# Four decoder layers in one kernel: values blocks and weight splits moved to earlier places of the plan

## The chip, the cores and the metric

One Trainium2 chip, 8 NeuronCores on two dies. The batch of 8 is spread one element to a core; the cores share nothing and all read the same weights from HBM. The metric is the device time in microseconds of the slowest core, as the median of several executions. Lower is better.

## The reference

Four cross-attention layers run one after another on x (112 x 512 for each batch element) with a context of 375 x 512. L0 and L3 are latent layers: keys and values come from the context and x together (487 rows), 16 heads of 32. L1 has two cross-attentions of 16 heads of 128 (plus one bias row in keys and values). L2 has 16 heads of 32. Each layer ends in an MLP of 512 to 2048 to 512, with a residual add and a norm between the parts:

```python
kv = (h @ kv_w + kv_b).reshape(b, p + k_len, NH, DH, 2)                 # L0, L3: h = concat(ctx, x)
attn = softmax(where(mask, einsum('bkhd,bnhd->bhkn', q, kmat) / DH, -inf))
out = rmsnorm(attn @ v @ out_w + out_b + residual, postnorm_w)
out = gelu(out @ mlp_w1 + mlp_b1) @ mlp_w2 + mlp_b2 + residual
x = x + cross_attention(layer_norm(x), ctx)                             # L1, twice (16 heads of 128)
x = x + gelu(layer_norm(x) @ w_fc1 + b_fc1) @ w_fc2 + b_fc2             # L1, L2
```

All of it is float32. The keys, values, out and second-MLP products use each operand as a high and a low part (fp32r), three matmuls for one product.

## The kernel before, in words

**The plan.** `make_plan` (L95) writes one list, PLAN, of 670 items such as `("keys", g, c)`. Every engine walks this same list in its own loop and does its share of each item it knows, in that order; semaphores link the shares. So an item's place in the list sets its place in the queues of TensorE (PE), ScalarE (ACT), VectorE (DVE) and GpSimd (POOL) together. `g` counts groups of 512 feature columns: group 0 is L0, 1 to 4 L1's first attention, 5 to 8 its second, 9 is L2, 10 is L3. Each group has four chunks `c` of 128 columns.

**The items.** `("split", unit, piece)`: ACT copies half a weight unit to its high part (L749), then DVE subtracts to get the low part (L889). `keys` (12 matmuls of 376 or 488 columns, L555 to L557) writes one chunk of K; ACT and DVE evict it (L750, L890). `values` (12 matmuls of 512 columns, the same lines) makes the V rows of 128 context positions for a whole group; ACT evicts it (L749). A group needs 3 values blocks, or 4 in a latent layer. `query` (L602, 32 records) makes the queries from the transposed normed rows hT; ACT adds the bias, and DVE splits it ("other queries": chunks 1 to 3). `scores` (L618), DVE's row minimum (L959 or L962), `exps` on ACT (L808), `norm` on DVE (L970, L974), `turn` (transposes, L630; ACT evicts, L749), `pv` (L643 or L651), `attended` (ACT L750, DVE L890), `out` (L555 to L557 into the bank O_B). In groups 0, 9 and 10 a chunk has four heads of 32, done as two pairs, `(g, c, 0)` and `(g, c, 1)`.

**Boundaries.** `boundary(i, between, behind)` (L184) puts `add` (DVE L997), `layernorm` (DVE L1005 to L1017, one step on POOL, L541), the items of `between`, warming matmuls, `turn_h` (four transposes, L672, evicted by ACT and DVE into hT, L750 and L1037), warming matmuls, the items of `behind`, `resid` (DVE L991, POOL's DMA). Warming matmuls (`WARM`, L86; L562) multiply the identity into a free bank; a count of 4 makes 8 records.

**The attention loops.** `head_attention` (L135) is for L1: for each chunk scores(c+1), turn(c), exps and norm(c+1), keys of the next group, out(c-1), pv(c), attended(c), and around them splits of coming units and values of the next group; in chunk 3 also the next group's first scores. `keys_ahead` and `values_ahead` tell how many blocks of the next group are done already. Groups 4 and 8, the last of their attention, have no query and no values of a next group in their chunks. `wide_attention` (L121) is for groups 0, 9 and 10; `fillers[n]` are the items that stand in its n-th pair. `mlp(m, behind)` (L169) runs four units u: split w2, fc1(u), fc2(u-1).

**Weights.** A unit is 1 MB, 512 columns of one matrix. SP loads units in the order in which the plan first names them, in two DMAs each (L507), into 12 slots. `place_units` (L277) gives a unit a slot for its low part (over the raw one) and, at its split, a slot for its high part. SP waits until the last reader of the slot's previous owner is done, and everything behind it on SP waits too; ACT waits likewise for the high slot. An MLP's first matrix and the queries' are used as they arrive, unsplit.

The edited places are in `make_plan`: the calls at L206 to L224, `head_attention`, `mlp`, and `WARM`; the rest (`split_item`, the `SPLIT` kinds, two lines in the loops of ACT and DVE) makes it possible to give ACT's and DVE's halves of a split different places.

Of the kernel before, what the change touches and what calls it, by code (L numbers as in the profile page):

```python
# [80 lines left out]
for _n, _k in VECTORS:  # L81
# [1 line left out]
    NV += _k  # L83


WARM = {("start", 0): 34, ("norm", 7): 12, **{("norm", i): 4 for i in (0, 1, 2, 3, 4)}, **{("h", i): 3 for i in range(8)},  # L86
        ("turn", 9, 0): 2, ("turn", 9, 1): 2, ("turn", 9, 2): 1, ("turn", 10, 0): 1, ("turn", 10, 1): 1, ("scores", 9): 3}


# [5 lines left out]
def make_plan():  # L95

    plan = []

    def put(*items):
        plan.extend(items)  # L110

    def both(unit):
        return [("split", unit, piece) for piece in (0, 1)]

    def split(unit, pieces=(0, 1)):
        put(*[("split", unit, i) for i in pieces])

    def pair(kind, g, n):
        return [(kind, g, n // 2, n % 2)] if 0 <= n < 2 * GC else []

    def wide_attention(g, fillers, between=()):  # L121

        for n in range(2 * GC):
            c = n // 2
            put(*pair("turn", g, n))
            if ("turn", g, n) in WARM:
                put(("warm", "turn", g, n))
            put(*pair("norm", g, n + 1), *pair("scores", g, n + 3), *pair("exps", g, n + 2), *fillers[n])
            if n % 2 == 1:
                if c > 0:  # L130
                    put(("out", g, c - 1))
                put(("pv", g, c), ("attended", g, c))
        put(*between, ("out", g, GC - 1))

    def head_attention(g, unit_ahead, between=(), keys_ahead=0, values_ahead=0):  # L135

        more = g + 1 in OF[g].groups
        for c in range(GC):
            if c < GC - 1:
                put(("scores", g, c + 1))  # L140
            put(("turn", g, c))
            if c < GC - 1:
                put(("exps", g, c + 1), ("norm", g, c + 1))
            if c == 0 and g - 1 in OF[g].groups:
                split(("v", g + 1), (1,))
            if c == GC - 1 and unit_ahead:
                split(unit_ahead, (1,))
            if c + keys_ahead < GC and ("keys", g + 1, c) not in between:
                put(("keys", g + 1, c + keys_ahead))
            if c > 0:  # L150
                put(("out", g, c - 1))
            put(("pv", g, c), ("attended", g, c))
            if c < 2:
                split(("o", g), (c,))
            if c == 2 and unit_ahead:
                split(unit_ahead, (0,))
            if more:
                if c == 2:
                    put(("query", g + 1), ("other queries", g + 1))
                if c == 3:  # L160
                    put(("scores", g + 1, 0), ("exps", g + 1, 0), ("norm", g + 1, 0))
                    split(("v", g + 2), (0,))
                if c + (c == 2) + values_ahead < 3 or (c == 3 and values_ahead == 0):
                    put(("values", g + 1, min(c, 2) + values_ahead))
            elif c == 3 and OF.get(g + 2) and OF[g + 2].kind == "bias":
                split(("v", g + 2))
        put(*between, ("out", g, GC - 1))

    def mlp(m, behind):  # L169

        for u in range(MU):
            put(("load", ("w1", m, u)))
            if u > 0:
                split(("w2", m, u))
            put(("fc1", m, u))
            if u == 0:
                split(("w2", m, u))
            if u > 0:
                put(("fc2", m, u - 1))
        for u in behind:  # L180
            split(u)
        put(("fc2", m, MU - 1))

    def boundary(i, between=(), behind=()):  # L184

        put(("add", i), ("layernorm", i), *between, ("warm", "norm", i), ("turn_h", i), ("warm", "h", i), *behind, ("resid", i + 1))

    def first_scores(g):

        return [("scores", g, 0), ("other queries", g), ("exps", g, 0), ("norm", g, 0)]  # L190

    put(("warm", "start", 0))

    split(("ctx", 0))
    put(("x_split", 0))
    split(("k", 0), range(pieces_of(("k", 0))))
    put(("prepare",), ("load", ("q", 0)))
    put(("keys", 0, 0), ("mask",), ("keys", 0, 1), ("query", 0))
    v_0, k_1, o_0, v_1 = both(("v", 0)), both(("k", 1)), both(("o", 0)), both(("v", 1))
    put(*pair("scores", 0, 0), v_0[0], *pair("exps", 0, 0), ("keys", 0, 2), v_0[1])  # L200
    put(*pair("scores", 0, 1), ("other queries", 0), *pair("exps", 0, 1), *pair("norm", 0, 0), ("other masks",), ("values", 0, 0))
    put(*pair("scores", 0, 2), ("values", 0, 1), ("resid", 0))
    wide_attention(0, [[("values", 0, 2), k_1[0]], [k_1[1], ("values", 0, 3)], [o_0[0], ("keys", 0, 3)], [o_0[1], ("keys", 1, 0)],
                       [v_1[0], ("keys", 1, 1)], [v_1[1], ("keys", 1, 2)], [("keys", 1, 3)], [("values", 1, 0)]], [("values", 1, 1)])
    boundary(0, [("values", 1, 2)])
    mlp(0, [("k", 2)])  # L206
    boundary(1, [("keys", 2, 0)], [*both(("v", 2)), ("query", 1), *first_scores(1), ("values", 2, 0)])

    head_attention(1, ("k", 3), (), 1, 1)
    for g in (2, 3):  # L210
        head_attention(g, ("k", g + 2))
    head_attention(4, ("k", 6), [("values", 5, 0)])
    boundary(2, [("values", 5, 1)], [("query", 5), *first_scores(5), ("values", 5, 2)])
    for g in (5, 6, 7):
        head_attention(g, ("k", g + 2))
    head_attention(8, None, [("keys", 9, 3)])
    boundary(3, [("values", 9, 0)])
    mlp(1, [("o", 9)])
    boundary(4, [("values", 9, 1)], [("query", 9)])
    v_10, o_10 = both(("v", 10)), both(("o", 10))  # L220
    put(*pair("scores", 9, 0), *pair("exps", 9, 0), ("other queries", 9), ("values", 9, 2), *pair("norm", 9, 0))
    put(*pair("scores", 9, 1), *pair("exps", 9, 1), ("warm", "scores", 9), *pair("scores", 9, 2))
    wide_attention(9, [[v_10[0]], [], [v_10[1]], [], [], [("values", 10, 0)], [], []], [("values", 10, 1)])
    boundary(5, [("values", 10, 2)])  # L224
    mlp(2, [("k", 10)])

    boundary(6, [], [("x_split", 1), ("query", 10), ("keys", 10, 0), ("keys", 10, 1)])
    put(*pair("scores", 10, 0), *pair("exps", 10, 0), ("other queries", 10), ("keys", 10, 2), *pair("norm", 10, 0))
    put(*pair("scores", 10, 1), *pair("exps", 10, 1), ("values", 10, 3), *pair("scores", 10, 2))
    wide_attention(10, [[o_10[0]], [("keys", 10, 3)], [o_10[1]], [], [], [], [], []])  # L230
    boundary(7)
    mlp(3, [])
    put(("add", 8))
    return plan


PLAN = make_plan()

NTH, _seen = {}, {}
# [11 lines left out]


READS = ("keys", "values", "query", "out", "fc1", "fc2")

UNITS, SPLITS, SPLIT_AT, LAST_READ = [], [], {}, {}
for _item in PLAN:
    _u = _item[1] if _item[0] in ("split", "load") else unit_of(_item) if _item[0] in READS else None
    if _u is not None and _u not in UNITS:
        UNITS.append(_u)
    if _item[0] == "split" and _u not in SPLITS:  # L260
        SPLIT_AT[_u] = sum(pieces_of(u) for u in SPLITS)
        SPLITS.append(_u)
    if _item[0] in READS:
        LAST_READ[_u] = _item
# [2 lines left out]

FIRST = {}
for _i, _item in enumerate(PLAN):
    _u = _item[1] if _item[0] in ("split", "load") else unit_of(_item) if _item[0] in READS else None  # L270
    if _u is not None:
        FIRST.setdefault(_u, _i)
DONE = {_u: PLAN.index(LAST_READ[_u]) if LAST_READ[_u] else PLAN.index(("split", _u, 1)) for _u in UNITS}
AHEAD = 6


def place_units():  # L277
# [2 lines left out]

    home, high = {}, {}
    idle, taken, owner, nth = list(range(SLOTS)), {}, [None] * SLOTS, 0
    splits = {PLAN.index(("split", u, 0)): u for u in SPLITS if u[0] != "ctx"}

    def enough(at, spare, following):
        soon = {u: list(slots) for u, slots in taken.items()}
# [16 lines left out]
    for at in range(len(PLAN)):  # L303
        for u in [u for u in taken if DONE[u] < at]:
            idle += taken.pop(u)
        while nth < len(UNITS) and idle and (FIRST[UNITS[nth]] <= at or enough(at, len(idle) - 1 - (at in splits), nth + 1)):
            u, slot = UNITS[nth], idle.pop(0)
# [4 lines left out]
        if at in splits:  # L312
            u, slot = splits[at], idle.pop(0)
# [49 lines left out]
def program(nc, ctx_d, xt_d, x_d, w_d, vec_d, rows_d, value_rows_d, mask_int_d, mask_bool_d, out_d):  # L363
    with ExitStack() as st:
# [10 lines left out]
        ctx = sb("ctx", [P, 2, KC, LX], F32R)  # L375
# [366 lines left out]
        def _(act):  # L742
# [111 lines left out]
            act.wait_ge(const, 5)  # L854
            load_table(ACT.Exp)
            for item in PLAN:
                if item[0] == "split":
                    split(item, *item[1:])
                elif item[0] == "x_split":
                    x_split_hi(item, *item[1:])  # L860
# [25 lines left out]
        def _(dve):  # L886
# [165 lines left out]
            dve.memset(mask_i[0:LQ, LP:LX], 0.0).then_inc(mask_clear, 1)  # L1052
            dve.memset(mask_i[0:LQ, LC:LP], MASKED).then_inc(mask_clear, 1)
            for item in PLAN:
                if item[0] == "split":
                    split(item, *item[1:])
                elif item[0] == "prepare":
                    prepare(item)
# [107 lines left out]
```

## Time and profile before

| | |
|---|---|
| median of 3 runs | 523.1 us (522.83 to 523.39) |
| the profiled execution | 523.27 us |
| its span on the slowest core (2) | 521.3 us (the others 517.4 to 521.1) |
| PE matmul busy | 500.8 us, 96%, 3424 records |
| PE weight load busy | 433.7 us, 83% |
| DVE busy | 310.1 us, 59% |
| ACT busy | 294.0 us, 56% |
| DMA | 84.2 MB, mean 162 GB/s |
| chain that ended last | PE 72%, issue 15%, DVE 6%, ACT 3%, DMA 2% |

The span runs from the first to the last instruction of a core; the time of an execution has some 2 us more around it. Matmuls are pipelined and their ends are modelled, so that consecutive ones overlap in the timeline: distances are best read from start to start. A number in brackets behind a timeline row is the idle time of its engine before it, and the work that ended it. Windows give, for each stretch, the length and then each engine's busy time.

### The profile page before, as it was taken

The numbers are of one execution on the slowest core, as the hardware profiler recorded it, in microseconds if no ns is written. First come the engines' busy times: TensorE is split into PE (matmuls) and PEld (weight loads), VectorE is DVE, ScalarE is ACT, GpSimd is POOL, SyncE is SP. The second block draws the span as 40 slices with busy tenths as digits, with TensorE's granted clock in tenths as the row PEclk, the third lists the DMA queues.
The fourth block names the chain that finished last, engine by engine and source line by source line (L and its number), as shares of the span: only waits on it lengthen the run. The fifth ranks groups of instructions, "written<-read, shape, count | busy, mean of one in ns | idle before, by whom it ended". The sixth has DMA issues, their size and how long they took to land.

```text
span 521.3 us, 9212 instructions; the slowest of 8 cores (517.4 to 521.3 us)
## 1 busy us (share of the span) xinstructions
PE 500.8 (96%) x3424; PEld 433.7 (83%) x3424; DVE 310.1 (59%) x684; ACT 294.0 (56%) x640; POOL 17.2 (3%) x38
## 2 busy tenths in 40 slices
PE   7899999999989999999999999999999999999897
PEld 7767789888969999988989989898876697876785
DVE  2486834766575656755564656637668365388372
ACT  2358745564465646745565655646458465279371
POOL 2000000010000000010000000000000000000000
PEclk9899999999999999999999999999999999999999
DMA  7998247991420725473080734768990069920000
GB/s 183 280 257 321 88 152 202 294 291 68 153 90 1 234 90 176 150 213 128 1 288 35 220 105 157 248 180 248 332 311 16 9 186 302 334 94 2 2 1 18
DMA packets 24394, 84.21 MB, mean 162 GB/s; under 512 B 3040, under 2 KB 3824, under 8 KB 24352
## 3 DMA queue, kind: packets, MB, share of 16 engines
q1 hardware_dynamic: 22848, 80.70, 49.6%
q0 software_dynamic: 1216, 2.55, 2.0%
q8 instruction: 29, 0.48, 0.4%
q10 hardware_dynamic: 288, 0.37, 0.3%
q14 instruction: 13, 0.11, 0.1%
HBM read 83.37 MB, written 0.23 MB: 160 GB/s over the span
## 4 chain that ended last, share of the span: by engine, by line
PE 72%; issue 15%; DVE 6%; ACT 3%; DMA 2%; POOL 1%; SPq 0%; POOLq 0%; ACTq 0%
PE bank L555 15%; PE bank L557 14%; PE bank L556 14%; PE bank L684 8%; PE bank L602 6%; PE bank L618 5%; PE bank L630 4%; DVE wsp L889 3%; PE bank L643 3%; DMA raw<-weights 2%; ACT wsp L749 2%; PE bank L562 1%; PE bank L651 1%; PE bank L672 1%; ACT prob L808 1%
## 5 line engine op out<-in xcount | busy, mean ns | idle before, releaser
L889 DVE TENSOR_TENSOR wsp<-raw,wsp 128x1024 fp32r<-128x1024 f32 (+1 forms) x100 | 118.0, 1202 | 38.1 <-ACT wsp L749 37.9
L749 ACT ACTIVATE wsp<-raw 128x1024 fp32r<-128x1024 f32 (+1 forms) x100 | 101.2, 1040 | 13.6 <-PE bank L557 12.7
L555 PE MATMUL bank<-ctx,wsp 128*128 128x376 f32 (+1 forms) x176 | 64.5, 366 | 3.7 <-DVE wsp L889 3.7
L556 PE MATMUL bank<-ctx,wsp 128*128 128x376 f32 (+1 forms) x176 | 60.9, 346 | 0.0
L557 PE MATMUL bank<-ctx,wsp 128*128 128x376 f32 (+1 forms) x176 | 60.8, 346 | 0.0
L684 PEld LDWEIGHTS bank<-hT,raw 128*128 128x128 f32 x512 | 58.7, 192 | 0.8
L684 PE MATMUL bank<-hT,raw 128*128 128x112 f32 x512 | 58.9, 275 | 0.0
L555 PE MATMUL bank<-wsp,ctx 128*128 128x512 f32 (+3 forms) x140 | 57.5, 411 | 0.8 <-DVE wsp L889 0.8
L557 PE MATMUL bank<-wsp,ctx 128*128 128x512 f32 (+3 forms) x140 | 55.2, 395 | 0.0
L556 PE MATMUL bank<-wsp,ctx 128*128 128x512 f32 (+3 forms) x140 | 55.0, 393 | 0.0
L749 ACT ACTIVATE V<-bank 128x512 f32<-128x512 f32 (+3 forms) x35 | 20.9, 597 | 47.0 <-PE bank L557 47.0
L618 PE MATMUL bank<-K,Q 32*112 32x488 f32 (+2 forms) x240 | 45.9, 374 | 1.1 <-issue 0.8
L602 PE MATMUL bank<-hT,raw 128*128 128x112 f32 x352 | 41.0, 275 | 0.0
L602 PEld LDWEIGHTS bank<-hT,raw 128*128 128x128 f32 x352 | 40.3, 192 | 0.1
L555 PEld LDWEIGHTS bank<-ctx,wsp 128*128 128x128 f32 x176 | 33.5, 190 | 7.3 <-issue 6.2
L630 PE MATMUL bank<-ident,prob 112*128 112x112 f32 (+3 forms) x272 | 36.5, 263 | 3.0 <-DVE prob L974 2.1
L630 PEld LDWEIGHTS bank<-ident,prob 112*128 112x128 f32 (+3 forms) x272 | 29.4, 142 | 9.4 <-issue 6.0
L890 DVE SCALAR_TENSOR_TENSOR K<-bank,vec,K 128x375 fp32r<-128x375 f32 (+2 forms) x44 | 27.5, 625 | 15.0 <-ACT K L750 15.0
L618 PEld LDWEIGHTS bank<-K,Q 32*112 32x112 f32 (+1 forms) x240 | 27.9, 172 | 9.9 <-issue 3.0
L808 ACT ACTIVATE prob<-prob,low 112x488 f32<-112x488 f32 (+1 forms) x48 | 31.8, 672 | 7.6 <-DVE low L962 7.6
L557 PEld LDWEIGHTS bank<-ctx,wsp 128*128 128x128 f32 x176 | 33.6, 191 | 1.2
L556 PEld LDWEIGHTS bank<-ctx,wsp 128*128 128x128 f32 x176 | 33.6, 191 | 1.0
(96 smaller groups left out, 767.5 us busy)
## 6 DMA issues: line engine op xcount, KB each, us to landing
raw<-weights SPq DMA_DIRECT2D x150, 512.0 KB, 7.9
brow<-bias_rows POOLq DMA_DIRECT2D x9, 224.0 KB, 7.0
raw<-weights SPq DMA_DIRECT2D x4, 256.0 KB, 11.7
raw<-ctx_t SPq DMA_DIRECT2D x2, 375.0 KB, 8.2
hT<-x_t ACTq DMA_DIRECT2D x1, 224.0 KB, 6.0
x<-x_rows POOLq DMA_DIRECT2D x1, 224.0 KB, 12.2
out<-x SPq DMA_DIRECT2D x1, 224.0 KB, 2.3
mask_i<-mask_int POOLq DMA_DIRECT2D x1, 164.1 KB, 10.6
```

Of the source, the lines that this page charges most:

```text
L555: pe.matmul(out, lhs(HI), rhs(HI), start=start, stop=False)
L556: pe.matmul(out, lhs(HI), rhs(LO), start=False, stop=False)
L557: return pe.matmul(out, lhs(LO), rhs(HI), start=False, stop=stop)
L602: last = pe.matmul(half_bank((T_B, Q_B), c), w[:, k, c * P:(c + 1) * P], hT[:, k, :], start=k == H_ORDER[0], stop=k == H_ORDER[-1])
L618: last = pe.matmul(S_B[S_USERS.index(user) % 2][0:LQ, 0:L.cols], Q[r, a, c * LQ:(c + 1) * LQ], K[r, slot, b, 0:L.cols], start=(a, b) == (H ...
L630: last = pe.transpose((T_B, Q_B)[n][0:m, t * LQ:(t + 1) * LQ], prob[0:LQ, score_row(g, SCORE[g, c] + j), t0:t0 + m], ident[0:LQ, 0:LQ])
L643: last = pe.matmul(PV_B[:, 0:LQ], V[0:m, g % 2, t, c * P:(c + 1) * P], PT[0:m, CHUNK[g, c] % 2, t * LQ:(t + 1) * LQ], start=t == 0, stop=t ...
L684: last = pe.matmul(b[:, c * LQ:(c + 1) * LQ], w[:, k, c * P:(c + 1) * P], hT[:, k, :], start=k == H_ORDER[0], stop=k == H_ORDER[-1])
L749: return act.activation(dst, src, ACT.Copy, scale=scale)
L808: act.activation(row, src, ACT.Exp, bias=low[0:LQ, n % 8:n % 8 + 1], scale=-1.0, accum_out=den[0:LQ, n % 8:n % 8 + 1]).then_inc(s_exp, 1)
L889: return dve.tensor_tensor(dst, src, hi.bitcast(F32), ALU.subtract)
L890: return dve.scalar_tensor_tensor(dst, src, bias, hi.bitcast(F32), ALU.add, ALU.subtract)
```

## The change

It moves three kinds of items and drops some warming matmuls.

- The first MLP: the splits of k2 come behind fc1(0,2) and those of v2 behind fc1(0,3); before, k2's stood behind fc2(0,2) and v2's behind turn_h(1).
- Boundary 1: values(2,0) stands beside keys(2,0), ahead of turn_h(1); values(2,1) directly behind turn_h(1); values(2,2) behind group 1's first scores, where values(2,0) was. Group 1's chunks hold no values block (two before).
- In groups 4 and 8 the second split of the o unit stands behind norm(c = 3), where it stood behind attended(c = 1).
- Boundary 3 has values(9,1) behind turn_h(3). Boundary 4 has ACT's half of v10's splits (`split hi`) and values(9,2) ahead of turn_h(4), and DVE's half (`split lo`) behind it. values(10,0) stands in L2's scores phase, where values(9,2) was. The attention of L2 holds none of the v10 splits and no values(10,0).
- The warming matmuls ahead of and behind turn_h(1), and those behind turn_h(3), are gone.
- By the changed order, k2 comes before w1(0,3) and w2(0,3) on SP's queue, and v10 before q9; most units get other slots.

```diff
-WARM = {("start", 0): 34, ("norm", 7): 12, **{("norm", i): 4 for i in (0, 1, 2, 3, 4)}, **{("h", i): 3 for i in range(8)},
+WARM = {("start", 0): 34, ("norm", 7): 12, **{("norm", i): 4 for i in (0, 2, 3, 4)}, **{("h", i): 3 for i in range(8) if i not in (1, 3)},
...
+    def halves(kind, unit):
+
+        return [("split " + kind, unit, piece) for piece in (0, 1)]
...
             if c < GC - 1:
                 put(("exps", g, c + 1), ("norm", g, c + 1))
+            if c == 2 and not more:
+                split(("o", g), (1,))
...
             put(("pv", g, c), ("attended", g, c))
-            if c < 2:
+            if c < 1 + more:
                 split(("o", g), (c,))
...
-    def mlp(m, behind):
+    def mlp(m, behind, spread={}):
...
             if u == 0:
                 split(("w2", m, u))
+            for unit in spread.get(u, ()):
+                split(unit)
             if u > 0:
                 put(("fc2", m, u - 1))
...
-    mlp(0, [("k", 2)])
-    boundary(1, [("keys", 2, 0)], [*both(("v", 2)), ("query", 1), *first_scores(1), ("values", 2, 0)])
-
-    head_attention(1, ("k", 3), (), 1, 1)
+    mlp(0, [], {2: [("k", 2)], 3: [("v", 2)]})
+    boundary(1, [("keys", 2, 0), ("values", 2, 0)], [("values", 2, 1), ("query", 1), *first_scores(1), ("values", 2, 2)])
+
+    head_attention(1, ("k", 3), (), 1, 3)
...
-    boundary(3, [("values", 9, 0)])
+    boundary(3, [("values", 9, 0)], [("values", 9, 1)])
     mlp(1, [("o", 9)])
-    boundary(4, [("values", 9, 1)], [("query", 9)])
-    v_10, o_10 = both(("v", 10)), both(("o", 10))
-    put(*pair("scores", 9, 0), *pair("exps", 9, 0), ("other queries", 9), ("values", 9, 2), *pair("norm", 9, 0))
+    boundary(4, [*halves("hi", ("v", 10)), ("values", 9, 2)], [*halves("lo", ("v", 10)), ("query", 9)])
+    o_10 = both(("o", 10))
+    put(*pair("scores", 9, 0), *pair("exps", 9, 0), ("other queries", 9), ("values", 10, 0), *pair("norm", 9, 0))
     put(*pair("scores", 9, 1), *pair("exps", 9, 1), ("warm", "scores", 9), *pair("scores", 9, 2))
-    wide_attention(9, [[v_10[0]], [], [v_10[1]], [], [], [("values", 10, 0)], [], []], [("values", 10, 1)])
+    wide_attention(9, [[], [], [], [], [], [], [], []], [("values", 10, 1)])
...
+SPLIT = ("split", "split hi", "split lo")
...
+def split_item(unit, piece):
+
+    return ("split", unit, piece) if ("split", unit, piece) in PLAN else ("split hi", unit, piece)
...
             for item in PLAN:
-                if item[0] == "split":
+                if item[0] in ("split", "split hi"):
                     split(item, *item[1:])
...
             for item in PLAN:
-                if item[0] == "split":
+                if item[0] in ("split", "split lo"):
                     split(item, *item[1:])
```

## Rows read from the trace of the kernel before

**Rows 1.** the head of the page, and the busy time of the engines
```profile
span 521.3 us, 9212 instructions; the slowest of 8 cores (517.4 to 521.3 us)
...
PE 500.8 (96%) x3424; PEld 433.7 (83%) x3424; DVE 310.1 (59%) x684; ACT 294.0 (56%) x640; POOL 17.2 (3%) x38
```

**Rows 2.** windows at the start: length, busy per engine, PEclk, DMA share, GB/s
```profile
11.42:15.16 3.74, 0.00 (x1) 0.03 (x1) 2.32 (x4) 2.77 (x5) 2.10 (x4) 1.00 1.04 377
15.46:18.87 3.41, 3.41 (x10) 2.81 (x9) 1.88 (x8) 0.72 (x2) 0.00 (x0) 0.50 1.00 151
```

**Rows 3.** windows around boundary 1, beside the query of boundary 2 (230.90)
```profile
111.77:113.60 1.83, 1.05 (x9) 0.86 (x8) 1.07 (x6) 0.66 (x2) 1.20 (x2) 1.00 0.93 166
114.04:114.73 0.69, 0.69 (x9) 0.69 (x8) 0.58 (x3) 0.68 (x3) 0.63 (x2) 1.00 1.01 214
114.73:118.66 3.93, 3.72 (x34) 3.54 (x32) 2.98 (x5) 2.74 (x6) 0.00 (x0) 1.00 0.99 371
230.90:234.39 3.49, 3.49 (x34) 3.49 (x33) 0.71 (x3) 0.70 (x3) 0.00 (x0) 1.00 0.95 368
119.27:122.04 2.77, 2.77 (x14) 2.24 (x13) 2.44 (x10) 0.67 (x2) 0.00 (x0) 1.00 0.20 69
125.51:128.37 2.86, 2.86 (x16) 2.32 (x14) 2.15 (x4) 1.57 (x3) 0.00 (x0) 1.00 0.01 3
```

**Rows 4.** timeline of PE, boundary 1 and the end of group 1: start, length
```profile
113.60 0.60 PE L672 MATMUL bank<-ident,prob 112*128 112x112 f32 x4 [0.79 <-DVE prob L1017]
...
118.66 0.77 PE L618 MATMUL bank<-K,Q 128*112 128x376 f32 x3 [0.21 <-DVE Q L889]
...
146.89 0.46 PE L555 MATMUL bank<-wsp,O 128*112 128x512 f32 x1 [1.08 <-DVE O L890]
```

**Rows 5.** timeline of DVE, end of the first MLP and boundary 1
```profile
108.22 2.36 DVE L889 TENSOR_TENSOR wsp<-raw,wsp 128x1024 fp32r<-128x1024 f32 x2 [1.77 <-ACT wsp L749]
110.50 0.68 DVE L997 TENSOR_TENSOR x<-bank,xb 112x512 f32<-112x512 f32 x1
...
113.00 0.55 DVE L1017 TENSOR_SCALAR prob<-x,moments,rstd 112x512 f32<-112x512 f32 x1 [0.69 <-POOL rstd L541]
...
115.81 2.36 DVE L889 TENSOR_TENSOR wsp<-raw,wsp 128x1024 fp32r<-128x1024 f32 x2 [0.86 <-ACT wsp L749]
```

**Rows 6.** DMA issues of the page: count, KB each, us to landing
```profile
raw<-weights SPq DMA_DIRECT2D x150, 512.0 KB, 7.9
```

**Rows 7.** timeline of PE, ends of groups 4 and 8
```profile
218.92 0.48 PE L630 MATMUL bank<-ident,prob 112*128 112x112 f32 x3 [0.31 <-DVE prob L974]
...
336.87 0.48 PE L630 MATMUL bank<-ident,prob 112*128 112x112 f32 x3 [0.34 <-DVE prob L974]
337.63 0.45 PE L555 MATMUL bank<-wsp,O 128*112 128x512 f32 x1 [0.28 <-DVE O L890]
```

**Rows 8.** timeline of DVE, end of group 8
```profile
333.69 1.23 DVE L889 TENSOR_TENSOR wsp<-raw,wsp 128x1024 fp32r<-128x1024 f32 x1 [0.46 <-ACT wsp L749]
...
337.16 0.33 DVE L890 SCALAR_TENSOR_TENSOR O<-bank,vec,O 128x112 fp32r<-128x112 f32 x1
```

**Rows 9.** windows: a block in L2's attention, that attention, and L3's
```profile
400.55:403.42 2.87, 2.87 (x16) 2.32 (x15) 1.34 (x7) 1.90 (x7) 0.00 (x0) 1.00 0.00 0
387.18:408.60 21.42, 19.77 (x206) 14.65 (x205) 14.69 (x50) 16.61 (x48) 0.00 (x0) 1.00 0.19 61
462.54:487.50 24.96, 23.15 (x251) 16.59 (x251) 18.01 (x52) 21.28 (x50) 0.00 (x0) 1.00 0.13 44
```

**Rows 10.** timeline of PE in L2's attention
```profile
391.42 0.79 PE L651 MATMUL bank<-turned,V 128*32 128x112 f32 x24 [0.38 <-issue]
...
406.45 0.81 PE L630 MATMUL bank<-ident,prob 112*128 112x112 f32 x6 [0.72 <-DVE prob L974]
```

**Rows 11.** timeline of ACT in L2's attention
```profile
389.59 1.05 ACT L749 ACTIVATE wsp<-raw 128x1024 fp32r<-128x1024 f32 x1
...
394.95 1.05 ACT L749 ACTIVATE wsp<-raw 128x1024 fp32r<-128x1024 f32 x1
```

More of the change, by code:

```diff
@@ L253 @@
 READS = ("keys", "values", "query", "out", "fc1", "fc2")
+SPLIT = ("split", "split hi", "split lo")
+def split_item(unit, piece):
+    return ("split", unit, piece) if ("split", unit, piece) in PLAN else ("split hi", unit, piece)
 UNITS, SPLITS, SPLIT_AT, LAST_READ = [], [], {}, {}
 for _item in PLAN:
-    _u = _item[1] if _item[0] in ("split", "load") else unit_of(_item) if _item[0] in READS else None
+    _u = _item[1] if _item[0] in (*SPLIT, "load") else unit_of(_item) if _item[0] in READS else None
     if _u is not None and _u not in UNITS:
         UNITS.append(_u)
-    if _item[0] == "split" and _u not in SPLITS:
+    if _item[0] in SPLIT and _u not in SPLITS:
         SPLIT_AT[_u] = sum(pieces_of(u) for u in SPLITS)
@@ L269 @@
 for _i, _item in enumerate(PLAN):
-    _u = _item[1] if _item[0] in ("split", "load") else unit_of(_item) if _item[0] in READS else None
+    _u = _item[1] if _item[0] in (*SPLIT, "load") else unit_of(_item) if _item[0] in READS else None
     if _u is not None:
         FIRST.setdefault(_u, _i)
-DONE = {_u: PLAN.index(LAST_READ[_u]) if LAST_READ[_u] else PLAN.index(("split", _u, 1)) for _u in UNITS}
+DONE = {_u: PLAN.index(LAST_READ[_u]) if LAST_READ[_u] else PLAN.index(split_item(_u, 1)) for _u in UNITS}
 AHEAD = 6
@@ L282, in place_units @@
     idle, taken, owner, nth = list(range(SLOTS)), {}, [None] * SLOTS, 0
-    splits = {PLAN.index(("split", u, 0)): u for u in SPLITS if u[0] != "ctx"}
+    splits = {PLAN.index(split_item(u, 0)): u for u in SPLITS if u[0] != "ctx"}
     def enough(at, spare, following):
```

## The prediction

> **What bounds the kernel now.** I read the cores first: core 2 sets the time, 3.9 us longer than the shortest core. The busy shares come next: TensorE has work for 500.8 of the 521.3 us [rows 1]. It runs one list of items in program order, so the time is the sum of the start-to-start distances in that list: an item's own matmuls, plus whatever it waits. The windows at the start show why core 2 is the slow one: TensorE stood idle from 11.42 to 15.16 us, and then for 3.41 us it ran at a granted clock of 0.50, the 1.2 GHz level, where everything later is at 1.00, the 2.4 GHz level [rows 2]. The first eleven units and all items up to the first MLP are the same in the new plan, so that loss stays and cancels. What the change can move is therefore (a) waits of TensorE, (b) dummy matmuls that stand in its list, (c) the price of a block where it stands. A sum of start-to-start distances is worked out below at each place that the diff touches.
>
> An idle gap costs more than its printed length: the query before L1's first scores takes 3.93 us to the next start with a printed wait of 0.21, the same query in front of L1's second attention 3.49 with none [rows 3, 4]. So 0.44 was lost, 0.23 more than printed (matmuls that follow each other without a wait overlap).
>
> **Boundary 1 (L0 to L1).** After keys(2,0), TensorE runs warming matmuls (8 records) and then waits 0.79 for the normalised row: 1.83 us together. After turn_h(1) come 6 more, 0.69 us; then the query with its late scores, 3.93 against 3.49 [rows 3, 4]. The new plan has values(2,0) in the first hole, values(2,1) in the second, and v2 is already split, so that the scores no longer wait for DVE's Q behind the two splits at 115.81 [rows 5]. Is the first hole closed? values(2,0) starts at 111.77 and takes 2.77 [rows 3], so turn_h starts at 114.54. The normalised row comes from DVE: add at 110.50, last step at 113.00 for 0.55 [rows 5], thus 113.55 even if nothing moved; the k2 splits that kept DVE until 110.58 also leave that place, and the add may start some 0.65 sooner. So TensorE is late by at least 1.0 us rather than the row, and the wait is gone. Gain: 1.83 + 0.69 + 0.44 = 2.96. The two values blocks cost 2.77 each here, against 2.86 where they stood among small items [rows 3]: 0.18 more. **Together 3.14.**
>
> The splits of k2 and v2 go into the first MLP, behind fc1(2) and fc1(3). Both engines have idle stretches there, like the 1.77 us of DVE ahead of the k2 splits; a pair takes 2.36 on DVE [rows 5] and 2.0 on ACT. By my count DVE ends w2's last split some 0.6 us later, at 104.8, and needs to be free at 105.4 for the gelus. I take 0, with bounds of 0 and 0.6 lost. K2's weights now come ahead of w1(0,3) on SP's queue; a half lands a median 7.9 us after issue [rows 6], and both slots are free when keys(1,3) is done, 27 us before the first use. For v10, which goes ahead of q9 on that queue, about 19 us lie between issue and first use, and q9 keeps 20. POOL's queue is untouched. DMA: 0.
>
> **Group 1 without its fillers.** Its chunks shrink to scores, turn, keys, out, pv, one split, exactly as groups 4 and 8 run now. Group 4 shows no wait in its first three chunks and one of 0.31 before its last turn, which in group 1 stands behind a whole query (3.5 us). The wait at the end of group 1, 1.08 for DVE's attended block [rows 4], hangs on the query's own outputs and the k3 splits, and stays. Taken at 0; by groups 4 and 8 as the worst rows it is at most 0.54 for each of three chunks, 1.6.
>
> **Groups 4 and 8.** The second o-split moves behind the last norm. In group 4 the row maximum of chunk 3 no longer queues behind the split on DVE, and turn(4,3)'s wait of 0.31 goes, with 0.23 of overlap: 0.54 [rows 7]. In group 8 there are two waits, 0.34 at the turn and 0.28 at out(8,2) [rows 7]. Here something is late next: DVE would do norm(8,3) at about 334.5 (its 0.73 us wait was for ACT), then the split of 1.23 once ACT has its half (about 335.4 to 336.6), then the keys' low half, then attended(8,2), which ended at 337.49 before [rows 8] and ends near 337.4 now. TensorE's wait moves from the turn to out(8,2), which starts when it did, give or take: gain 0.1, bounds +0.5 and -0.3. **Together 0.64.**
>
> **Boundary 3 to the end of L2.** The warming matmuls behind turn_h(3), 6 records, leave (0.69, as [rows 3]), values(9,1) enters: +2.77. At boundary 4 values(9,2) takes the place of values(9,1), and in the scores phase values(10,0) that of values(9,2): 0 both. ACT's v10 halves (1.05 each) fall behind its table load, before the values' eviction, in an idle stretch; DVE's two (2.36) between its turn_h, which ends near 377.4, and the first Q at 379.6, so that Q is late by 0.1 and the scores at 380.9 are not. 0. In the attention of L2, values(10,0) leaves the place between turn(9,2,1) and out(9,1): from 400.55 to 403.42 in the old list, -2.87 [rows 9].
>
> Is that filler needed there? It covered the softmax chain: turn(9,3,1) at 406.45 waits 0.72 even with it [rows 10]. But the two v10 splits leave ACT and DVE in the same stretch. At 389.59 ACT began a split of 1.05 between an exponential and the eviction of turn(9,0,1), and at 394.95 the next [rows 11]; DVE's 1.22 followed each. I went through the list with the old durations: ACT evicts turn(9,0,1) by 390.5 instead of 391.3, pv(9,0) starts near 391.0, turn(9,1,0) at 391.75, turn(9,1,1) at 393.5, turn(9,2,1) near 398.4, 1.5 us sooner than its 399.96. From there: out(9,1) at 399.0; pv(9,2) waits for ACT's turned block until 400.2 (a new wait of some 0.35); attended(9,2) comes behind ACT's exponentials, then norm(9,3,1) on DVE; turn(9,3,1) near 402.6 with a wait of some 0.85. values(10,1), at 408.60 before, starts near 404.75: 3.85 sooner, which is 2.87 + 1.5 - 0.5. Net of the part: -0.69 + 2.77 - 3.85 = **-1.77**. Bounds: if the chain did not come sooner at all, values(10,1) would stay at 408.60 and the part would cost 2.1; if every wait of the stretch went (21.42 less 19.77 of work is 1.65 [rows 9], of which 0.38 and 0.72 are the largest [rows 10], and some 0.8 of overlap with them), it would gain 3.2. I take the value near the gainful end, since the splits are 2.1 us of the engine that evicts every turn, and the row of 389.59 stands exactly ahead of the wait.
>
> **Sum.** 3.14 + 0.64 + 1.77 = 5.55, say 5.5. The profiled execution took 523.27 with a span of 521.3; the median is 523.1. So 523.1 - 5.5 = 517.6, with a span near 515.8.
>
> **Rivals.** (1) *The softmax chain of L2 holds.* For it: the 0.72 wait despite the filler. Against: the splits in front of the first waits. Then only 3.14 + 0.64 - 2.1 = 1.7 is gained: 521.4. Half of it gives 519.5.
> (2) *Group 1 turns bound by ACT and DVE.* Up to 1.6 given back: 519.2. Against: group 4's three quiet chunks.
> (3) *Slower: the clock falls in L2's attention.* Where the filler stood, TensorE would have only transposes and narrow matmuls and short waits for 17 us, and the dummy matmuls kept at the turns might not hold the 2.4 GHz level. At 1.2 GHz work takes up to twice as long, so a low stretch of 3.4 us costs 1.7; all 17 us, 8.5: 526.1. It decides the sign once more than 11 us are low. For it: a fall is possible in this kernel, after an idle of 3.74 us [rows 2]. Against: the new idles are under 1 us each, the stretch of 21.4 us in L2 with its 1.65 us of waits and that of L3, with 1.8 us of them and no filler in its second half, are at 1.00 throughout [rows 9].
> The Trainium skill (TensorE: Matmul & The Clock Gate, "A second HAM failure mode: psum-queue depth-cycling") describes frequent short idles between groups of matmuls as a cause of a clock that swings between its levels; by it the time would be that of rival 3, and by the row of L3 it stays as forecast. The trace so far shows no such swing.
> (4) *The change doesn't do what it says*: a slot or a split is late and the moved values block waits at a boundary. A values block that waits for its split there holds turn_h and with it everything; 1.2 us for each DVE half, at three places, gives 521 or so.
>
> **Numbers.** Forecast with its own spread (516.4 to 518.8): 0.70. Rival 1, whole or half: 0.13. Rival 2: 0.07. Rival 3: 0.05. Rival 4: 0.05. The range goes from 516.2 (all waits of L2 gone, group 8's end) to 520.8, which leaves out rival 3 and the worst of 1 and 4. A measurement of this kernel tells about 0.2%, 1 us, from no change. Rival 1 whole is still 1.7 below 523.1, so faster is 0.90; 0.04 within; 0.06 slower.
>
> **What would show it.** In the new profile: no wait at turn_h(1) and none at the first scores of group 1; values(2,1) and values(9,1) directly behind turn_h(1) and turn_h(3); no wait at turn(4,3); in group 8 none at the turn and a longer one at out(8,2); from the first L2 turn to values(10,1) about 17.6 us instead of 21.4, with the last wait under 1 us; granted clock 1.00 there. Wrong would be: waits of TensorE in group 1's chunks, a wait over 2 us in L2's second half, a clock below 1.00 after the first 20 us, or a wait for wsp at a boundary.

## The result and the profile after

The changed kernel took 516.9 us in the median of three executions (516.66 to 517.14) against 523.1 for the kernel before (522.83 to 523.39): 6.2 us less, a ratio of 0.988 (95% interval 0.9862 to 0.9898). A fourth execution of each, at 537.81 and 539.55 us, is left out, since in some executions cores of one die are granted a lower clock, and in the experiments below cores 0 to 3 are in every one (0.81 in stretches, whatever the kernel), so that cores 4 to 7 alone are read there. The forecast was 517.6, in a range of 516.2 to 520.8. The profiled execution took 516.9 us, with a span of 514.9 on core 2.

The head of the page of the changed kernel and its TensorE row, to be held against [rows 1]:

```profile
span 514.9 us, 9173 instructions; the slowest of 8 cores (512.0 to 514.9 us)
...
PE 497.1 (97%) x3404; PEld 430.9 (84%) x3404; DVE 309.0 (60%) x684; ACT 293.2 (57%) x640; POOL 17.2 (3%) x38
```

20 matmul records are gone, the warming ones, and the span is 6.4 us shorter. Not all of that belongs to the plan. The windows of the start on core 2 (as [rows 2]):

```profile
11.44:14.32 2.88, 0.01 (x2) 0.04 (x1) 2.23 (x4) 2.88 (x6) 2.11 (x4) 1.00 1.03 408
15.46:18.87 3.41, 3.41 (x10) 2.76 (x10) 0.89 (x6) 0.24 (x1) 0.00 (x0) 0.51 0.98 267
```

The same idle and the same fall of the granted clock stand there, but the idle, which is a wait for the first split weights, is 0.86 us shorter in this execution. To keep the start out, I measure **the length of TensorE's list**: from the start of the first fc1 to the modelled end of the last matmul. One row of the source view gives nearly all of it, the start of the first and of the last fc1 record. Before, then after:

```profile
L684 PE MATMUL bank<-hT,raw x512: 257/275/275, 84.1 to 512.0; 128*128 128x112 f32 x171
```
```profile
L698 PE MATMUL bank<-hT,raw x512: 257/275/275, 83.3 to 505.6; 128*128 128x112 f32 x171
```

That is 427.9 against 422.3. From the unrounded starts and with the last fc2 it is 433.7 against 428.2, on every core to 0.1: **5.5 us**, the sum that was forecast.

Boundary 1 in the timeline of TensorE (a row of each block is shown; against [rows 3, 4]):

```profile
110.91 0.40 PE L569 MATMUL bank<-wsp,ctx 128*128 128x512 f32 x1
...
113.69 0.55 PE L686 MATMUL bank<-ident,prob 112*128 112x112 f32 x4
114.01 0.47 PE L569 MATMUL bank<-wsp,ctx 128*128 128x512 f32 x1
...
116.87 3.72 PE L616 MATMUL bank<-hT,raw 128*128 128x112 f32 x32
120.36 0.75 PE L632 MATMUL bank<-K,Q 128*112 128x376 f32 x3
```

None of these rows has a wait in brackets any more. values(2,0) runs from 110.91, turn_h follows it without a gap, values(2,1) follows that, and from the query to the first scores it is 3.49 us, the distance of the query at boundary 2 [rows 3]. The end of group 1 kept its wait of 1.08.

The ends of groups 4 and 8 on TensorE, and DVE in group 8 (against [rows 7, 8]):

```profile
214.56 0.45 PE L644 MATMUL bank<-ident,prob 112*128 112x112 f32 x3
```
```profile
331.36 0.82 PE L657 MATMUL bank<-prob,V 128*128 128x112 f32 x6
332.02 0.45 PE L644 MATMUL bank<-ident,prob 112*128 112x112 f32 x3
333.12 0.45 PE L569 MATMUL bank<-wsp,O 128*112 128x512 f32 x1 [0.65 <-DVE O L904]
```
```profile
330.98 1.23 DVE L903 TENSOR_TENSOR wsp<-raw,wsp 128x1024 fp32r<-128x1024 f32 x1 [0.33 <-ACT wsp L763]
332.12 0.60 DVE L904 SCALAR_TENSOR_TENSOR K<-bank,vec,K 128x376 fp32r<-128x376 f32 x1
332.64 0.33 DVE L904 SCALAR_TENSOR_TENSOR O<-bank,vec,O 128x112 fp32r<-128x112 f32 x1
```

The last turns of the two groups wait no longer. In group 8 the wait went one item on: out(8,2) now waits 0.65 for DVE's attended block, which stands behind the split and the keys: 0.65 in place of 0.34 and 0.28.

L2's attention from its first turn to values(10,1), the item behind turn(9,2,1), and the two remaining waits (against [rows 9, 10]):

```profile
384.77:402.21 17.44, 16.32 (x194) 11.98 (x193) 12.58 (x48) 14.07 (x44) 0.00 (x0) 1.00 0.22 85
```
```profile
396.52 0.46 PE L569 MATMUL bank<-wsp,O 128*112 128x512 f32 x1
...
397.71 0.79 PE L665 MATMUL bank<-turned,V 128*32 128x112 f32 x24 [0.27 <-issue]
...
400.06 0.81 PE L644 MATMUL bank<-ident,prob 112*128 112x112 f32 x6 [0.83 <-DVE prob L988]
```

17.44 us against 21.42, at a granted clock of 1.00. These 4.0 us can be told apart here. Up to the end of turn(9,2,1), behind which values(10,0) stood before, the only items that left are the v10 splits: it was 13.37 us from the first turn (387.18 to 400.55, [rows 9]) and is now 11.75 (384.77 to 396.52). So 1.6 us belong to the splits. The other 2.4 are the block's 2.87 less about 0.5 of longer waits behind it.

### The profile page after: what moved, and what is told of

The parts are those of the page before. It is cut to its first block, busy times and chain, and to the rows that moved or that the text cites. A ratio compares the mean times of both kernels' runs of the same rounds, so it can differ in the third digit from the quotient of the medians.

```text
span 514.9 us, 9173 instructions; the slowest of 8 cores (512.0 to 514.9 us)
## 1 busy us (share of the span) xinstructions
PE 497.1 (97%) x3404; PEld 430.9 (84%) x3404; DVE 309.0 (60%) x684; ACT 293.2 (57%) x640; POOL 17.2 (3%) x38
## 4 chain that ended last, share of the span: by engine, by line
PE 75%; issue 15%; DVE 5%; ACT 3%; DMA 2%; POOL 0%; SPq 0%; POOLq 0%; ACTq 0%
PE bank L569 15%; PE bank L571 14%; PE bank L570 14%; PE bank L698 8%; PE bank L616 7%; PE bank L632 5%; PE bank L644 4%; PE bank L657 4%; DVE wsp L903 2%; DMA raw<-ctx_t 2%; PE bank L576 1%; ACT wsp L763 1%; PE bank L665 1%; ACT prob L822 1%; PE bank L686 1%
```

## The experiments

Twelve kernels ran, e1 to e8 on one chip and f1 to f4 on another, with the kernel before timed beside them. The number to read is the list's length, on cores 4 to 7 of the profiled execution: where the clock holds it repeats to 0.1 us from core to core, and f1, the changed kernel again, gives the same 428.2 as the first comparison. The 433.7 of the kernel before is from the first comparison's trace. The mean span is that of all executions of these cores with a mean clock of at least 0.998; before's was 518.6 to 518.8.

| kernel | list, us | against before | against the change | mean span, us |
|---|---|---|---|---|
| before | 433.7 | | +5.5 | 518.7 |
| changed (f1) | 428.2 | -5.5 | | 513.1 |
| e1 boundary 1 alone | 430.7 | -3.0 | | 515.9 |
| e2 L2 alone | 431.8 | -1.9 | | 516.8 |
| e3 o-split alone | 433.1 | -0.6 | | 518.0 |
| e4 warming back | 430.4 | | +2.2 | 515.4 |
| e5 no warming in L2 | 427.8, where the clock held | | -0.4 | 512.4 |
| e6 filler back | 434.6 to 438.1 | | +6.4 to +9.9 | none |
| e7 keys later | 427.8 | | -0.4 | 512.7 |
| e8 o-split sooner | 428.2 | | 0.0 | 513.0 |
| f2 no warming in L2's scores | 428.2, where the clock held | | 0.0 | 513.7 |
| f3 no warming at L2's turns | 427.8 | | -0.4 | 512.6 |
| f4 v2 split later | 428.2 | | 0.0 | 513.1 |

**The change by parts (e1, e2, e3).** The edits are those of the change's diff, one part at a time: for e1 the calls of `mlp(0, ...)`, `boundary(1, ...)`, `head_attention(1, ...)` and the warming of boundary 1; for e2 those of boundaries 3 and 4 and of L2, with the warming behind turn_h(3); for e3 the two lines on `("o", g)`.

> Kernel before with the part up to group 1 alone: k2 and v2 split in the first MLP, values(2,0) and (2,1) at boundary 1, values(2,2) behind the first scores, no warming matmuls at boundary 1. Theory (the sum of start-to-start distances on TensorE): 3.0 us faster than before, 520.1; the two waits of 0.79 and 0.21 gone, those at the end of group 1 (1.08) kept. Rival (what is gained at the boundary is given back later because ACT and DVE pace group 1): under 1.5 us faster.

> Kernel before with the L2 part alone: values(9,1) at boundary 3 without its warming matmuls, values(9,2) and ACT's v10 halves at boundary 4, DVE's halves behind it, values(10,0) in the scores phase. Theory: 1.9 us faster (0.7 + 4.0 - 2.8), 521.3. Rival (the gain of the whole change in L2 came from somewhere else, such as slots given out anew or the start): no change or up to 2 us slower.

> Kernel before with the second o-split of groups 4 and 8 moved behind the last norm, nothing else. Theory: 0.5 us in group 4 and 0.1 in group 8, 0.6 together, 522.6, at the edge of what is measured; in the trace turn(4,3) without a wait, and in group 8 one wait of 0.65 at out(8,2) in place of 0.34 and 0.28. Rival (the wait at turn(4,3) is only passed on, to pv or out): 0.1 or nothing.

3.0, 1.9 and 0.6, as the list has it. Their sum is 5.5, and so is the whole: the parts don't help or hinder each other. The rivals fall: a gain given back in group 1, a gain of L2 that came from elsewhere, and a wait at turn(4,3) that is only passed on. Of e1, TensorE's timeline on core 5 shows the same distance from query to scores as the change, 3.49 us:

```profile
110.65 0.55 PE L686 MATMUL bank<-ident,prob 112*128 112x112 f32 x4
...
113.83 3.72 PE L616 MATMUL bank<-hT,raw 128*128 128x112 f32 x32
117.32 0.75 PE L632 MATMUL bank<-K,Q 128*112 128x376 f32 x3
```

**The warming matmuls of boundaries 1 and 3 (e4).**

```diff
-WARM = {("start", 0): 34, ("norm", 7): 12, **{("norm", i): 4 for i in (0, 2, 3, 4)}, **{("h", i): 3 for i in range(8) if i not in (1, 3)},
+WARM = {("start", 0): 34, ("norm", 7): 12, **{("norm", i): 4 for i in (0, 1, 2, 3, 4)}, **{("h", i): 3 for i in range(8)},
```

> Changed kernel with the warming matmuls of boundaries 1 and 3 put back (8 records ahead of turn_h(1), 6 behind it, 6 behind turn_h(3)). Theory: TensorE is now late at these places, so they are paid in full: 0.9 + 0.7 + 0.7 = 2.3 us slower than the change, 519.3. Rival (they lie in waits that the trace hides, as they did before): under 0.5 us slower, 517.5.

2.2 us, of 2.3 expected: they are paid in full once TensorE is the late one.

**How late TensorE is at boundary 1 (f4).**

```diff
-    mlp(0, [], {2: [("k", 2)], 3: [("v", 2)]})
+    mlp(0, [("v", 2)], {2: [("k", 2)]})
```

> Changed kernel with v2 split behind fc2(0,2) of the first MLP, where k2 was before (k2 stays early). DVE's add of boundary 1 then starts some 0.65 us later. Theory (TensorE is late by 1.0 us or more at turn_h(1)): no wait there and no change, within 0.1 in TensorE's list. Rival (part of the gain at boundary 1 came from the sooner add): 0.3 to 0.7 us slower.

0.0. On core 6, DVE's add came behind the splits again, and its last step for the normalised row ended at 109.72; TensorE began turn_h(1) at 110.65, and DVE could move the first turned rows to hT only at 111.24:

```profile
104.38 2.36 DVE L903 TENSOR_TENSOR wsp<-raw,wsp 128x1024 fp32r<-128x1024 f32 x2 [1.77 <-ACT wsp L763]
106.66 0.68 DVE L1011 TENSOR_TENSOR x<-bank,xb 112x512 f32<-112x512 f32 x1
...
109.17 0.55 DVE L1031 TENSOR_SCALAR prob<-x,moments,rstd 112x512 f32<-112x512 f32 x1 [0.69 <-POOL rstd L555]
...
111.24 0.69 DVE L1051 TENSOR_SCALAR hT<-bank,vec 128x112 f32<-128x112 f32 x2 [0.93 <-PE bank L686]
```

The 0.93 before the last row is DVE waiting for TensorE, and the row lay ready 0.93 us before turn_h(1). So the sooner add is worth nothing. What the plan needs of the first MLP is that v2 is split before the boundary, since two of its values blocks now stand there.

**Filler against splits in L2 (e6).**

```diff
-    put(*pair("scores", 9, 0), *pair("exps", 9, 0), ("other queries", 9), ("values", 10, 0), *pair("norm", 9, 0))
+    put(*pair("scores", 9, 0), *pair("exps", 9, 0), ("other queries", 9), *pair("norm", 9, 0))
...
-    wide_attention(9, [[], [], [], [], [], [], [], []], [("values", 10, 1)])
+    wide_attention(9, [[], [], [], [], [], [("values", 10, 0)], [], []], [("values", 10, 1)])
```

> Changed kernel with values(10,0) back in L2's attention (the old place) and none in the scores phase; v10 stays split at boundary 4. It tells the two parts of the 4.0 us apart: the filler that left and the splits that left. Theory: in the attention the block covers the waits of 0.27 at pv(9,2) and part of the 0.83 at turn(9,3,1), so it costs about 2.3 there; in the scores phase 2.8 us leave, but the first scores then wait for row minimum, exponential and norm, 2.5 us or more. Sum 1.5 to 2.5 us slower than the change, 519.0. Rival (the position of the filler does not matter, only the splits do): 517.0 within 0.5.

Far slower than either theory: the list is 6.4 to 9.9 us longer than the changed kernel's. The windows of core 6 from the scores phase on, and TensorE's timeline where the clock fell:

```profile
378.90:382.10 3.20, 2.10 (x17) 1.44 (x13) 2.59 (x12) 1.39 (x5) 0.00 (x0) 1.00 0.95 324
382.10:392.30 10.20, 10.20 (x67) 7.99 (x64) 5.78 (x22) 5.49 (x17) 0.00 (x0) 0.50 0.39 154
392.30:402.70 10.40, 10.38 (x96) 7.39 (x98) 5.74 (x23) 8.11 (x25) 0.00 (x0) 1.00 0.01 2
```
```profile
378.17 1.14 PE L632 MATMUL bank<-K,Q 32*112 32x376 f32 x6 [0.74 <-DVE low L976]
379.25 0.94 PE L576 MATMUL bank<-ident 128*128 128x128 f32 x6
381.28 1.33 PE L632 MATMUL bank<-K,Q 32*112 32x376 f32 x6 [1.09 <-DVE low L976]
```

Without the values block between the first scores, TensorE waits for DVE's row minima, 0.74 and 1.09 us. Then it is granted 0.50, the 1.2 GHz level, for 10.2 us, and has work for all of that time: it, and not the softmax chain, is the bound. In the profiled execution all four cores have such a stretch, of 10 to 21 us; in the other five their mean clocks, 0.974 to 0.990, say the same. Until the clock fell the waits behaved much as expected: counted from the first fc1, the second scores came 2.1 us sooner than in the changed kernel and the third only 0.6, of the 2.8 of the block that had left. What the block would have cost in the attention can't be read from this run, since the clock covers it.

**What holds the clock in L2 (e5, f2, f3).** e5 takes away all warming of L2 (its edit is shown), f2 only the 6 records of the scores phase, `("scores", 9): 3`, and f3 only the 10 at the turns, `("turn", 9, ...)`:

```diff
-        ("turn", 9, 0): 2, ("turn", 9, 1): 2, ("turn", 9, 2): 1, ("turn", 10, 0): 1, ("turn", 10, 1): 1, ("scores", 9): 3}
+        ("turn", 10, 0): 1, ("turn", 10, 1): 1}
```

> Changed kernel without the warming matmuls in L2's scores phase and attention (16 records: 6, 4, 4, 2). They take 2.1 us of TensorE's list there. Theory: the clock stays at 1.00, since the idles stay short, and the softmax chain on ACT and DVE takes over, so that most of the 2.1 us turns into waits: 0 to 1.0 us faster, 516.5. Rival (they hold the clock, and the stretch falls to the 1.2 GHz level without them): a granted clock under 1.00 between 380 and 402 us, and 2 us slower or more.

> Changed kernel without the 6 warming records of L2's scores phase; those at L2's turns stay. Theory (the clock hangs on the whole lot of dummy matmuls, and the scores phase, where the falls of e5 began, is the thin place): the granted clock falls to 0.50 near 383 us in some executions and cores, 4 us or more there, and is 1.00 in others, 0.3 us faster. Rival (the turns' warming alone holds it): 1.00 everywhere, 0 to 0.5 us faster.

> Changed kernel without the 10 warming records at L2's turns; the 6 of the scores phase stay. Theory: as for the other half, falls in some executions, beginning a little later, near 386 us. Rival: 1.00 everywhere, since the falls began in the scores phase; the time within 0.4 of the change.

Executions of a core with a fall in L2: e5 12 of 20, f2 8 of 16, f3 0 of 20, the changed kernel (f1) 0 of 24; executions in which all four cores had a mean clock under 0.95 are not counted. Where no trace was kept a fall is read from the core's mean clock: 0.979 to 0.989 in e5 and f2, and 0.995 or more in f3. In f1 it is 0.995 or more but for one core at 0.992, taken as no fall here: the shortest fall in L2, of 10.2 us in e6, makes 0.989, and a stretch of 6.8 us at the start makes 0.993 on core 7 of e1. The traces alone say the same: a stretch of 0.50 in L2 on three of four cores in e5 and in f2, and on none of the four in the nine runs that keep the six records and a values block in the scores phase. e6 keeps the records without the block, and falls. So the six records of the scores phase matter, which stand where TensorE otherwise waits 0.73, and those at the turns don't; the records alone are not enough. The program doesn't settle whether a fall comes: f2 on core 7 fell, and f2 on core 4, with a wait of 0.74 at the same place, did not (windows: the scores phase, then the attention; last, the end of the scores phase on core 4 of f1, where TensorE has no wait):

```profile
376.00:384.30 8.30, 7.57 (x50) 5.49 (x48) 6.02 (x25) 4.50 (x14) 0.00 (x0) 1.00 0.99 273
384.30:404.80 20.50, 20.50 (x144) 14.89 (x144) 10.41 (x39) 12.32 (x37) 0.00 (x0) 0.50 0.25 94
```
```profile
376.00:384.30 8.30, 7.56 (x50) 5.61 (x49) 6.03 (x24) 4.21 (x13) 0.00 (x0) 1.00 0.95 199
384.30:400.00 15.70, 14.60 (x163) 10.60 (x161) 11.75 (x46) 13.61 (x43) 0.00 (x0) 1.00 0.31 124
```
```profile
380.00:384.70 4.70, 4.70 (x38) 3.55 (x37) 3.32 (x13) 3.58 (x10) 0.00 (x0) 1.00 1.01 383
```

The falls cost 5.7 to 8.1 us in the profiled f2 (lists of 433.9 to 436.3 against 428.2 on core 4). The theory for e5, a clock that stays at 1.00, was wrong. That for f2 was right on the falls, but without one nothing was gained where 0.3 us had been expected: the six records cost nothing, as they stand in a wait. For f3 my theory was wrong and its rival right: 1.00 throughout L2, and 0.4 us faster, since those records sit in TensorE's path.

**Two tries to go further (e7, e8).** e7 moves keys(2,3) behind the query, e8 the second o-split of group 8 one chunk sooner:

```diff
+            if g == 1:
+                put(*[("keys", 2, n) for n in {0: (1,), 1: (2,), 3: (3,)}.get(c, ())])
-            if c + keys_ahead < GC and ("keys", g + 1, c) not in between:
+            elif c + keys_ahead < GC and ("keys", g + 1, c) not in between:
```
```diff
-            if c == 2 and not more:
+            if c == (1 if g == 8 else 2) and not more:
```

> Changed kernel with keys(2,3) moved from chunk 2 of group 1 to its chunk 3, behind the query. Theory: at the end of group 1 it covers the waits of 1.08 at out(1,3) and 0.36 at turn(2,0), worth about 1.9 with their overlaps; in chunk 2, pv(1,2) waits for ACT's turned block about 0.3 more. 1.2 to 1.6 us faster than the change, 515.6. Rival (the chain behind the query, DVE's k3 split and attended(1,3), moves back by as much as keys' eviction adds): 0 to 0.5 faster.

> Changed kernel with group 8's second o-split one chunk sooner, behind norm(8,2). Theory: DVE's attended(8,2) no longer stands behind the split of 1.23, so the wait of 0.65 at out(8,2) goes and no wait comes at turn(8,3): 0.5 to 0.8 us faster, 516.4. Rival (the split then delays keys(9,1) and attended(8,1) in chunk 1 and the wait moves there): no change.

Both times the rival had the size right, 0.4 us and nothing. For e8 it had the place wrong: chunk 1 has no wait, the waits are in chunk 3. Waits of e7 on core 6, and of e8 on core 5:

```profile
129.94 0.46 PE L571 MATMUL bank<-wsp,O 128*112 128x512 f32 x1 [0.34 <-DVE O L906]
...
139.71 0.46 PE L571 MATMUL bank<-wsp,O 128*112 128x512 f32 x1 [0.39 <-DVE O L906]
...
141.51 0.48 PE L646 MATMUL bank<-ident,prob 112*128 112x112 f32 x3 [0.36 <-DVE prob L990]
```
```profile
331.44 0.48 PE L644 MATMUL bank<-ident,prob 112*128 112x112 f32 x3 [0.19 <-DVE prob L988]
332.20 0.46 PE L569 MATMUL bank<-wsp,O 128*112 128x512 f32 x1 [0.28 <-DVE O L904]
```

In e7 the block that fills a wait also puts its eviction ahead of attended(1,3) on ACT and DVE, so 0.39 of the 1.08 stays, the 0.36 at turn(2,0) stays too, and out(1,1) waits a new 0.34: 0.4 us is left of the 1.2 to 1.6. In e8 the split stands in front of the keys' eviction, the attended block and the row minimum of the next chunk on DVE, and the waits are those of before in small: 0.19 for 0.34 at turn(8,3), and 0.28 again at out(8,2).

**The start (f1).**

> The changed kernel itself, once more, beside the parts. From the first fc1 on TensorE's list should be 5.5 us shorter than before's on every core that keeps its clock, to 0.1, as it was; a difference beyond that in the execution's time belongs to the start. Rival (the 0.7 us by which the first comparison beat the sum belong to the change): cores at 1.00 are 6.2 us below before's from first to last instruction, as a mean.

The list is 5.5 us shorter again, and the mean span 5.7 (518.8 to 513.1, single cores spread over some 3 us), nearer to the theory than to the rival's 6.2. The rest of the first comparison's 6.2 lies ahead of the list: on core 2 the first fc1 started at 84.1 before and at 83.3 after, and no item ahead of it was changed.

e7 and f3 are each 0.4 us below the changed kernel in the list. Together they might give 0.8; that was not run.

## Why the prediction held, point by point

- **Boundary 1**: 3.14 forecast, 3.0 measured, in the change and alone. Both holes closed, Q's wait gone, and TensorE the late one, by 0.93 us in f4 where at least 1.0 had been worked out. The part of 2.96 came in full: from the start of the first hole to the first scores it was 6.89 us (111.77 to 118.66), and is 9.45 (110.91 to 120.36) with two blocks of 2.77 in it, 2.98 less. The missed term is the 0.18 for dearer blocks among small items: next to nothing of it came, and a values block behind turn_h takes 2.86 as well (114.01 to 116.87).
- **Group 1 without its fillers**: no wait in its chunks, and the 1.08 kept. Right; groups 4 and 8 were the right pattern. The MLP took the splits at no cost: the first hole began 27.7 us behind the first fc1, and values(2,0), in its place, 27.6.
- **Groups 4 and 8**: 0.64 forecast, 0.6 measured (e3). The wait that moves to out(8,2) is there, with 0.65.
- **Boundary 3 to L2**: 1.77 forecast, 1.9 measured. The new wait at pv(9,2) is 0.27 for 0.35, that at turn(9,3,1) 0.83 for 0.85. The estimate, between bounds of 2.1 lost and 3.2 gained, came from walking three queues with old durations, and the steps in between came out too. Put on the old time scale by L2's first turn (387.18 before, 384.77 after), pv(9,2) starts at 400.1 for 400.2, turn(9,3,1) at 402.5 for 402.6 and values(10,1) at 404.6 for 404.75. That it works to 0.1 us is, as I see it, because no operation changed, only its place; no run tests that.
- **The total**: the list gave what was forecast. The median is 0.7 us lower still, by the start, which the prediction had cancel; it varies by more than that from core to core, and the forecast had no term for it.
- **The slower rival**: its mechanism exists in this very stretch, and the prediction placed it half right. It looked at the attention, where the filler left; the thin place is the scores phase just ahead of it (e6, f2), and a fall there lasts through most of the attention. The changed kernel keeps both a values block and the six dummy records there, and its clock held. The prediction had not worked that out, so that much is luck. I gave the rival 0.05 on the argument that the new idles are under 1 us and that such idles had brought no fall so far; in e6 and f2 falls came behind idles of 0.74 and 1.09, and of 0.73, among narrow matmuls. The changed kernel with values(10,0) put back in the attention (e6) has a list of 434.6 to 438.1, longer than the kernel before.

The rule of the Trainium skill that the prediction drew on (TensorE: Matmul & The Clock Gate, "A second HAM failure mode: psum-queue depth-cycling") names frequent short idles between groups of matmuls as a cause of a clock that swings. e6, with its windows at 1.00, 0.50 and 1.00 again, agrees as far as one fall and one return go; the attention of the changed kernel, at 1.00 with waits of 0.27 and 0.83, shows no swing.

## What to carry to other kernels

When one engine is busy for 96% and runs a fixed list, compare start-to-start distances: here a gap cost its printed length and about 0.2 us of lost overlap, and filling it with work that has to be done anyway saves the gap, the dummy work in it, and the place where the work was. Ask of each moved block what its eviction now stands in front of (e7, e8). And ask where the block leaves TensorE with narrow work and waits: the clock may hang on it, and a fall here cost 5.7 to 8.1 us, more than the whole change gained.

## What the runs showed of the hardware

A granted clock of 0.50 came behind idles much shorter than at the start: 3.74 and 2.88 us there, but only 0.74 and 1.09 among narrow matmuls in e6, and 0.73 in f2, where 8 of 16 executions of a core fell and the others, with the same program, did not. The length of the idle alone doesn't decide: later in the list TensorE waits 1.51 us in both kernels (until 443.89 before, until 437.50 after), and the granted clock stays at 1.00. Three dummy matmuls (six records, 0.94 us) in the wait of the scores phase went with a clock of 1.00 in the changed kernel: no fall in 24 executions of a core.
